# A 3125-row graph network in one program: norms, gates and attention rearranged, and own rows turned and multiplied inside the mean aggregations

## The chip, the cores and the metric

The kernel runs on one core of a Trainium2 chip, as one launch. The metric is the device time of a whole execution in microseconds (us). Before the change it is 9049.83 us, the median of three runs (9045.71 to 9049.96).

## The reference, cut to what matters

Eight sub-layers work one after the other on a matrix `x` of 3125 rows of 256 float32 values, with 50000 edges (`src`, `dst`, sorted by `dst`). Each adds its result to `x`, and each begins with a layernorm without weights:

```python
def _layernorm(x, axis=-1, eps=1e-05):
    m = jnp.mean(x, axis=axis, keepdims=True)
    v = jnp.var(x, axis=axis, keepdims=True)
    return (x - m) / jnp.sqrt(v + eps)
```

The sub-layers are: three graph convolutions; a mixture of 16 experts (top two by `x @ gate_w + gate_b`), whose result is `layernorm(x + moe) * gamma + beta`; a graph attention with 8 heads; a mixture of 8 experts (top one); a weighted graph convolution; a mixture of 8 experts of which two are used for all rows, again ending in a norm with gamma and beta; three SAGE layers; and 8 experts weighted by a softmax gate. The parts that the change touches are the norms, the gates, the attention and the SAGE layers:

```python
# attention, after k, q, v
score = jnp.einsum('ehd,ehd->eh', q[dst], k[src]) * rel_pri / sqrt_dk
attn = softmax of score over the edges of each dst
agg = jax.ops.segment_sum(v[src] * attn[:, :, None], dst, num_segments=n)
return (agg @ Wa.T + ba) * alpha + h * (1.0 - alpha)
# SAGE, three layers
agg = jax.ops.segment_sum(x[src], dst, num_segments=n) / deg
h = agg @ Wl[i] + bl[i] + x @ Wr[i]
x = relu(batchnorm(h))
```

## The kernel before, in words

The rows stand in on-chip memory as 25 groups of 128 (`G` = 25, one row per partition). `X` is the running sum, `T` the normed rows, `ACC` and `ODD` two accumulators with 264 columns a group (`AW`), `B2` (which shares memory with `ODD`) the normed rows turned, that is, with the features on the partitions. Each engine has its own instruction stream, written out by hand with semaphores; a `Fori` is a hardware loop, everything else is unrolled. Stages are separated by `nc.Block()`s, and nearly nothing of one stage runs beside another.

**Norms.** `row_stats` (L521 to L545) takes five groups at a time: five `bn_stats` (L539), five `bn_aggr` (L542), one copy (L544), each waiting for the one before. `layernorm` (L548 to L612) then forms 1/sqrt (DVE L561 to L565, ACT L587). Without `turn`, a DVE loop normalises one group a pass (L568). With `turn`, which the mixtures use, DVE normalises into a ring of two buffers (L574), ACT copies from there to `T` (L591), TensorE (PE) turns the buffer with two transposes (L602), and DVE copies the bank to `B2` (L580). `add_normed` (L1697 to L1736) adds `ACC` to `T` group by group (L1708) between the statistics, normalises in a loop (L1717), then multiplies by gamma, adds beta and adds to `X` in three operations over all 6400 columns (L1726 to L1728).

**Gates.** `gate_logits` (L1040 to L1083) stages each group's turned rows in a ring (DVE L1059), loads them into PE as weights, streams the 16 or 8 columns of the gate through them (L1077) and adds the bias by a matmul with a row of ones (L1079). DVE copies out (L1064). PE takes float32 as two passes, so each matmul has two records in the profile.

**Aggregations.** `aggregate` (L819 to L895) runs seven times. POOL gathers 128 rows per tile by an indirect DMA (L805), 416 tiles in 26 rounds of two halves of eight. ACT copies the tile indexes of the half after next (L790) when that half's last products are through. DVE builds one-hot matrices (L869), PE multiplies them with the gathered rows into one of eight banks (L849), and DVE adds the bank to `ACC` or `ODD` (L879). `attend` (L1997 to L2081) is the same with the value rows: DVE first multiplies each gathered row by its edge shares, both operands in on-chip memory (L2053), and ACT copies the shares beside the rows (L2029). `edge_scores` gathers key rows at the same rate and multiplies them with rows in a bank (L1831).

**Attention around it.** Two `fold`s (L2084, loads L2101, matmuls L2109 and L2113) prepare weights. `project` (L615 to L759) takes the 25 groups through PE: DVE stages a group (here by `plain`, L2173), PE turns it (L707), ACT copies, PE multiplies by three weights (L723), DVE adds biases (L693). Meanwhile POOL runs `keep` (L2175 to L2183) as its `aside`: three operations over 6400 columns that put the residual into `X`. After `attend` an output loop (L2191 to L2243) weighs, turns, multiplies and adds to `X`.

**SAGE.** Each layer (L2563 to L2588) stores `T` as a table, aggregates, and calls `project` with two inputs, the mean rows (L2582) and the own rows (L2585), both turned and multiplied by `wl` and `wr`, with the bias as a matmul; ACT copies the result to `ACC` (L743). `batchnorm_relu` follows.

Of the kernel before, what the change touches and what calls it, by code (L numbers as in the profile page):

```python
# [13 lines left out]
P = 128  # L14
# [3 lines left out]
KD = D // P  # L18
# [529 lines left out]
def layernorm(c, turn=False, eps=1e-5):  # L548

    nc, s = c.nc, c.s  # L550
    with ExitStack() as ctx:
        sb = c.scratch(ctx)
        stats, agg = sb("ln_stats", [P, 6 * CH], FP32), sb("ln_agg", [P, 2 * CH], FP32)
        ring = sb("ln_ring", [P, 2 * D], FP32)
        before = 3 * (G // CH) + 3
        with nc.Block() as block:
            @block.vector
            def _(v):
                ch = Chain(v, s["vec"], row_stats(c, v, stats, agg, lambda g: c.rows(c.X, g), 0))
                pair = c.stat_pair[:, :].rearrange("p (g n) -> p g n", n=2)  # L560
                ch.link(nc.vector.tensor_copy(c.mean[:, :], pair[:, :, 0]))  # L561
# [4 lines left out]
                if not turn:  # L566
                    with v.Fori(0, G) as g:
                        nc.vector.tensor_scalar(c.rows(c.T, g), c.rows(c.X, g), c.mean[:, bass.ds(g, 1)],  # L568
                                                c.rstd[:, bass.ds(g, 1)], ALU.subtract, ALU.mult).then_inc(s["vec"].sem, 1)
                else:  # L570
                    def normed(g, b):
                        v.wait_ge(s["turned"].sem, s["turned"].at(g - 1))
                        v.wait_ge(s["rows_ready"].sem, s["rows_ready"].at(g - 1))
                        nc.vector.tensor_scalar(ring[:, b * D:(b + 1) * D], c.rows(c.X, g), c.mean[:, bass.ds(g, 1)],  # L574
                                                c.rstd[:, bass.ds(g, 1)], ALU.subtract, ALU.mult).then_inc(s["vec"].sem, 1)

                    def out(g, b):
                        v.wait_ge(s["turned"].sem, s["turned"].at(g + 1))
                        dst = c.B2[:, :].rearrange("p (k n) -> p k n", k=KD)[:, :, bass.ds(g * P, P)]
                        nc.vector.tensor_copy(dst, c.bank[b][:, 0:D].rearrange("p (k n) -> p k n", k=KD))\  # L580
                            .then_inc(s["turned_out"].sem, 1)
                    per_tile(v, normed, out)

            @block.scalar
            def _(act):
                act.wait_ge(s["stats_ready"].sem, s["stats_ready"].at(1))
                nc.scalar.activation(c.rstd[:, :], c.rstd[:, :], ACT.Sqrt).then_inc(s["act"].sem, 1)  # L587
                if turn:
                    def copy(g, b):
                        act.wait_ge(s["vec"].sem, s["vec"].at(before + 1 + g))  # L590
                        nc.scalar.activation(c.rows(c.T, g), ring[:, b * D:(b + 1) * D], ACT.Copy)\  # L591
                            .then_inc(s["rows_ready"].sem, 1)
                    per_tile(act, copy, lambda g, b: None)

            @block.tensor
            def _(pe):
                if turn:
                    def turned(g, b):
                        pe.wait_ge(s["vec"].sem, s["vec"].at(before + 1 + g))
                        pe.wait_ge(s["turned_out"].sem, s["turned_out"].at(g - 1))  # L600
                        for k in range(KD):
                            last = nc.tensor.transpose(c.bank[b][:, k * P:(k + 1) * P],  # L602
                                                       ring[:, b * D + k * P:b * D + (k + 1) * P], c.ident[:, :])
                        last.then_inc(s["turned"].sem, 1)
                    per_tile(pe, turned, lambda g, b: None)
# [2090 lines left out]
```

## Time and profile before

| what | value |
| --- | --- |
| median of three runs | 9049.83 us |
| the profiled execution, its own time | 9045.67 us |
| span of the profile | 9043.9 us |
| mean granted TensorE clock | 0.725 of full speed (full is 2.4 GHz) |
| instructions in the span | 117804 |
| gathers of the seven aggregations and `attend` | 416 each |

A row of the profile has the line of the kernel, the engine, the operation, what it writes and reads, and then either start and duration (a timeline: "start us, us", with consecutive equal instructions as one row, x their number, and in brackets how long the engine had been idle and what released it) or, in a table of groups, busy time, mean ns of one instruction, the idle time before them and its releasers. A window row has its bounds and length, then for each engine busy time and number of instructions in it, the granted clock, the DMA engines' busy share and GB/s. Since instructions on an engine overlap at their ends, the pitch of a run (its length less the last instruction, by the number of the others) is less than the duration of one.

### The profile page before, as it was taken

Reading aid. Unit: us, or ns where it says so; the run is one execution under the profiler, and the core shown is the slowest. Engines: PE = TensorE matmul, PEld = TensorE weight load, DVE = VectorE, ACT = ScalarE, POOL = GpSimd, SP = SyncE. Lnnn points to the kernel's source line nnn. Section 1 sums busy time; section 2 is a strip of 40 time slices with the busy share of each in tenths; the row PEclk is TensorE's granted clock in tenths of the full one; section 3 lists DMA queues with packets and bytes.
Section 4 is the critical chain, followed back from the end, with each engine's and each line's share of the span. In section 5 each row is a group of like instructions: output and inputs, shape, how many; then the busy total and the mean of one; then the engine's idle time right before and its main releaser. Section 6 shows DMA issues by size and latency. Waiting matters only on the chain. (4 is left out here: it accounts for less than half of the span.)

```text
span 9043.9 us, 117804 instructions
## 1 busy us (share of the span) xinstructions
PE 6316.5 (70%) x20434; PEld 3812.6 (42%) x20435; DVE 4105.7 (45%) x11458; ACT 1212.9 (13%) x3476; POOL 4622.5 (51%) x4697
## 2 busy tenths in 40 slices
PE   4715878978638436745557958864887887787798
PEld 4712333333226324433336743333334334334576
DVE  6563444454520256676651035544543543543333
ACT  2200000000002102210012320011001001001233
POOL 2774767767537316747746017710772772772000
PEclk9998656555559768867776975567657667667799
DMA  0002343343327503323321533310332332331000
GB/s 28 2 2 68 105 106 103 104 105 105 80 97 226 161 27 98 104 64 91 91 48 36 156 98 105 104 34 20 105 105 48 104 105 47 106 104 35 13 13 23
DMA packets 427316, 718.02 MB, mean 79 GB/s; under 512 B 131359, under 2 KB 277874, under 8 KB 427186
## 3 DMA queue, kind: packets, MB, share of 16 engines
q0 software_dynamic: 211936, 512.30, 21.0%
q1 hardware_dynamic: 215250, 204.22, 7.4%
q8 instruction: 53, 0.87, 0.0%
q14 instruction: 77, 0.63, 0.0%
HBM read 643.62 MB, written 72.57 MB: 79 GB/s over the span
## 5 line engine op out<-in xcount | busy, mean ns | idle before, releaser
L849 PE MATMUL bank<-ag_rows,ag_hot 128*128 128x256 f32 x5824 | 3117.1, 650 | 831.0 <-DVE ag_hot L869 348.8
L849 PEld LDWEIGHTS bank<-ag_rows,ag_hot 128*128 128x128 f32 x5824 | 1361.4, 287 | 2585.0 <-issue 1059.1
L805 POOL DMA_INDIRECT ag_rows<-sage_table,ag_idx x1248 | 1183.9, 949 | 1103.5 <-ACT ag_idx L790 739.8
L805 POOL DMA_INDIRECT ag_rows<-gcn_table,ag_idx x1248 | 1184.1, 949 | 536.8 <-issue 371.2
L879 DVE TENSOR_TENSOR ACC<-ACC,bank 128x256 f32 x1456 | 609.4, 419 | 1333.0 <-PE bank L849 1178.2
L879 DVE TENSOR_TENSOR ODD<-ODD,bank 128x256 f32 x1456 | 607.8, 417 | 534.8 <-PE bank L849 533.6
L805 POOL DMA_INDIRECT at_rows<-v_table,at_idx x416 | 468.0, 1125 | 200.3 <-issue 117.6
L200 POOL DMA_INDIRECT rec_dram_dst<-out_rec,slot x391 | 425.1, 1087 | 279.6 <-DVE slot L405 160.7
L869 DVE TENSOR_SCALAR ag_hot<-iota,rec_dst 128x128 f32<-128x128 f32 x2496 | 524.0, 297 | 38.7 <-issue 37.4
L790 ACT ACTIVATE ag_idx<-rec_dst 128x4 int32 (+1 forms) x624 | 127.9, 208 | 3011.4 <-PE bank L849 2904.5
L805 POOL DMA_INDIRECT es_rows<-k_table,es_idx x416 | 395.9, 952 | 235.1 <-ACT es_idx L790 117.8
L2019 PE MATMUL bank<-at_rows,at_hot 128*128 128x264 f32 x832 | 308.1, 542 | 297.5 <-DVE at_rows L2053 297.2
L805 POOL DMA_INDIRECT ag_rows<-w_table,ag_idx x416 | 394.9, 949 | 206.4 <-issue 122.1
L200 POOL DMA_INDIRECT rec_dram_src<-out_rec,slot x391 | 376.1, 962 | 230.9 <-issue 118.7
L2019 PEld LDWEIGHTS bank<-at_rows,at_hot 128*128 128x128 f32 x832 | 222.2, 277 | 383.3 <-issue 303.0
L1591 DVE COPY rt_out<-bank 128x256 f32<-128x256 f32 x102 | 43.3, 424 | 739.6 <-PE bank L1532 739.6
L1794 PE MATMUL bank<-ODD,es_hot_t 128*128 x832 | 336.6, 503 | 18.3 <-DVE es_prod L1831 16.5
L1258 DVE TENSOR_TENSOR ex_tmp<-bank,ex_b 128x256 f32<-128x256 f32 x250 | 106.1, 425 | 465.0 <-PE bank L1201 454.0
L1238 ACT ACTIVATE ex_hid<-bank,ex_column 128x320 f32<-128x320 f32 x400 | 239.6, 599 | 445.8 <-PE bank L1189 261.0
L1176 PE MATMUL bank<-ODD,ex_w 128*128 128x320 f32 x960 | 272.4, 440 | 32.5 <-DMA ex_b<-in_L_ffn_b 19.2
L1201 PE MATMUL bank<-ex_w,ex_hid 128*128 128x256 f32 x1200 | 283.7, 386 | 2.4 <-DVE ex_tmp L1258 1.0
L1530 PE MATMUL bank<-rt_w,rt_hid 128*128 128x256 f32 x1104 | 259.8, 384 | 0.0
(431 smaller groups left out, 7939.1 us busy)
## 6 DMA issues: line engine op xcount, KB each, us to landing
rt_w<-in_L_ffn_w SPq DMA_DIRECT2D x132, 512.0 KB
rt_w<-in_L_ffn_Wd SPq DMA_DIRECT2D x36, 1024.0 KB
ag_rows<-gcn_table,ag_idx POOLq DMA_INDIRECT x1248
ag_rows<-sage_table,ag_idx POOLq DMA_INDIRECT x1248
rt_x<-L_sent SPq DMA_DIRECT2D x102, 128.0 KB
L_returned<-rt_out SPq DMA_DIRECT2D x102, 128.0 KB
sage_table<-T SPq DMA_DIRECT2D x3, 3200.0 KB
L_sent<-zeros SPq DMA_DIRECT2D x1, 8448.0 KB
```

The source lines that it names most:

```text
L200: c.nc.gpsimd.indirect_dma_start(order.dram[:, :], bass.IndirectOffsetOnAxis(ap=order.slot[:, t:t + 1], axis=0), order.records[:, t * 4:(t ...
L790: c.nc.scalar.activation(idx_ring[:, h * HALF + q * QUARTER:h * HALF + (q + 1) * QUARTER], record(c, key)[0][:, bass.ds(k * HALF + q * QUA ...
L805: nc.gpsimd.indirect_dma_start(rows[:, j * stride:j * stride + D], None, table[:, :], bass.IndirectOffsetOnAxis(ap=idx_ring[:, j:j + 1], a ...
L849: nc.tensor.matmul(c.bank[j][:, 0:D], hot[:, q * P:(q + 1) * P], rows[:, q * D:(q + 1) * D], start=True, stop=True).then_inc(s["product"]. ...
L869: ins = nc.vector.tensor_scalar(hot[:, q * P:(q + 1) * P], c.iota[:, 0:P], low[:, t], None, ALU.is_equal)
L879: nc.vector.tensor_tensor(acc, acc, c.bank[j][:, 0:D], ALU.add).then_inc(s["summed"].sem, 1)
L1176: last = nc.tensor.matmul(c.bank[bank][:, 0:HT], w1[:, (slot * KD + k) * width + f * P:(slot * KD + k) * width + (f + 1) * P], xt[:, k, ck ...
L1201: last = nc.tensor.matmul(outcome_bank(n), h(hid2, q, k, t * P, P), w2[:, (slot * nf + k) * D:(slot * nf + k + 1) * D], start=(k == 0), st ...
L1238: nc.scalar.activation(h(hid if stage == 0 else hid2, q, f, half * HT, HT), c.bank[(f * 2 + half) % 4][:, 0:HT], fn, bias=bias, scale=scale)\
L1530: nc.tensor.matmul(o, hid[:, (q * nf + k) * P:(q * nf + k + 1) * P], w2_ring[:, (r * nf + k) * D:(r * nf + k + 1) * D], start=(k == 0), st ...
L1794: nc.tensor.matmul(c.bank[4 + j % 4][:, 0:D], hot_t[:, (j % 4) * P:(j % 4 + 1) * P], c.rows(c.B2, g), start=True, stop=True).then_inc(s["p ...
L2019: nc.tensor.matmul(c.bank[j][:, 0:AW], hot[:, q * P:(q + 1) * P], rows[:, q * LINE:q * LINE + AW], start=True, stop=True).then_inc(s["prod ...
```

## The change

- `layernorm`: all 25 `bn_stats`, then all 25 `bn_aggr` straight into place, unrolled, without copies. Without `turn`, DVE normalises 14 groups and ACT 11 (a scale and a shift per row, the shift computed by one more small DVE operation). With `turn`, DVE writes `T` directly, PE turns from `T` into four banks, and ACT copies to `B2`.
- `gate_logits`: the gate is the weight, 512 turned rows are streamed at a time (7 chunks, two halves of the features each); ACT adds the bias while copying out; PE turns each group's result back with a matmul by the identity; DVE copies.
- `add_normed`: the addition of `ACC` in five chunks of five groups, statistics as above, ACT normalises all 25 groups, DVE multiplies by gamma and adds to `X` in five chunks each. Beta is added to `X` earlier (`shifted`), at the start of DVE's stream in `routed` and in `experts`.
- Attention: `keep` is gone from `project`; two DVE operations over 6400 columns take its place, one in each `fold` ahead of its wait for loads (`beside`).
- `attend`: ACT writes the shares a second time, into bank 6 or 7, and DVE weighs the rows with that copy. Products rotate over six banks.
- `aggregate` has a new argument `own`, used by the three SAGE layers: six banks for the sums; in each round after the first, PE also turns one group of `T` (two transposes into bank 6, after product 5 of the first half) and multiplies it by `wr` plus bias (into bank 7, after product 5 of the second half). ACT brings the group to a buffer, copies the turned group out of bank 6 and the result from bank 7 back to `T`, in its stream between the index copies.
- The output loop of the attention is now the function `project_add`, unchanged in its order; SAGE uses it too, with the mean rows alone, and DVE adds the product to `T` into `ACC`.

The diff, cut to its core:

```diff
 def layernorm(c, turn=False, eps=1e-5):
+                for i in range(parts):
+                    for g in range(i * CH, (i + 1) * CH):
+                        last = nc.vector.bn_stats(stats[:, g * 6:(g + 1) * 6], x3[:, g, :])
+                    last.then_inc(s["rows_ready"].sem, 1)
...
+                for g in range(mine):
+                    nc.vector.tensor_scalar(t3[:, g, :], x3[:, g, :], pair[:, g, 0:1], c.rstd[:, g:g + 1], ALU.subtract, ALU.mult)\
+                        .then_inc(s["summed"].sem, 1)
...
+                    for g in range(G):
+                        act.wait_ge(s["turned"].sem, s["turned"].at(g + 1))
+                        nc.scalar.activation(b3[:, :, g * P:(g + 1) * P], c.bank[g % 4][:, 0:D].rearrange("p (k n) -> p k n", k=KD),
+                                             ACT.Copy).then_inc(s["turned_out"].sem, 1)
...
+                    for g in range(mine, G):
+                        nc.scalar.activation(t3[:, g, :], x3[:, g, :], ACT.Identity, scale=c.rstd[:, g:g + 1],
+                                             bias=shift[:, g:g + 1]).then_inc(s["outcome"].sem, 1)
...
 def aggregate(...)
-            nc.tensor.matmul(c.bank[j][:, 0:D], hot[...], rows[...])
+            if own:
+                before = j - 5 if j >= 6 else j - 1 if j < 2 else j - 7
+            pe.wait_ge(s["summed"].sem, s["summed"].at(k * HALF + before))
+            nc.tensor.matmul(c.bank[j % banks][:, 0:D], hot[...], rows[...])
...
+                    with act.Fori(2, rounds) as i:
+                        stage(i * 2, 0, False)
+                        take(i - 2)
+                        bring(i - 1)
+                        stage(i * 2 + 1, 1, False)
+                        turn(i - 1)
+                    take(G - 1)
...
 def gate_logits(...)
+                    for k in range(KD):
+                        last = nc.tensor.matmul(c.bank[i % 2][0:width, 0:n], w[:, k * width:(k + 1) * width],
+                                                xt[:, k, i * wide:i * wide + n], start=(k == 0), stop=(k == KD - 1))
...
+                    for t in range(tiles(i)):
+                        last = nc.tensor.matmul(c.bank[2 + i % 2][:, t * width:(t + 1) * width],
+                                                across[:, i % 2 * wide + t * P:i % 2 * wide + (t + 1) * P],
+                                                c.ident[0:width, 0:width], start=True, stop=True)
...
 def attend(...)
+                    nc.scalar.activation(beside[h], part, ACT.Copy).then_inc(s["exps_ready"].sem, 1)
...
-                            w3[:, q, D:AW].unsqueeze(2).broadcast_to([P, HEADS, DK]), ALU.mult)
+                            beside[h][:, j, :].unsqueeze(2).broadcast_to([P, HEADS, DK]), ALU.mult)
...
 sage
-            project(c, [mean_rows, own_rows], [([wl, wr], bl[:, :], ("sbuf", lambda g: c.rows(c.ACC, g, D, AW)))])
+            project_add(c, mean_rows, wl, with_own)
```

## Rows read from the trace of the kernel before

**Rows 1.** The page, part 1: busy time and share of the span by engine.

```profile
PE 6316.5 (70%) x20434; PEld 3812.6 (42%) x20435; DVE 4105.7 (45%) x11458; ACT 1212.9 (13%) x3476; POOL 4622.5 (51%) x4697
```

**Rows 2.** Windows over the four norms that do not turn, added.

```profile
sum 123.26, PE 0.00 PEld 0.00 DVE 90.99 ACT 2.18 POOL 0.00; mean PE 0.00 PEld 0.00 DVE 22.75 ACT 0.55 POOL 0.00
```

**Rows 3.** Windows over the four turning norms, the first and the sum.

```profile
2467.42:2510.55 43.13, 16.72 (x50) 7.25 (x50) 31.29 (x108) 10.66 (x26) 0.00 (x0) 0.50 0.00 0
...
sum 175.23, PE 66.46 PEld 29.64 DVE 125.35 ACT 43.66 POOL 0.00; mean PE 16.61 PEld 7.41 DVE 31.34 ACT 10.91 POOL 0.00
```

**Rows 4.** Windows over both gates added, then over both `add_normed` added.

```profile
sum 78.58, PE 74.47 PEld 71.25 DVE 22.82 ACT 0.00 POOL 0.00; mean PE 37.24 PEld 35.62 DVE 11.41 ACT 0.00 POOL 0.00
...
sum 122.50, PE 0.00 PEld 0.00 DVE 104.10 ACT 2.33 POOL 0.00; mean PE 0.00 PEld 0.00 DVE 52.05 ACT 1.17 POOL 0.00
```

**Rows 5.** Windows: the attention's output loop; then the three SAGE projections added.

```profile
4648.16:4678.69 30.53, 29.54 (x150) 23.25 (x150) 19.03 (x50) 9.58 (x25) 0.00 (x0) 0.92 0.00 1
...
sum 231.23, PE 228.08 PEld 164.32 DVE 41.39 ACT 78.10 POOL 0.00; mean PE 76.03 PEld 54.77 DVE 13.80 ACT 26.03 POOL 0.00
```

**Rows 6.** Timeline of DVE at the end of the first norm.

```profile
735.26 1.73 DVE L539 BATCH_NORM_STATS2 ln_stats<-X 128x6 f32 x5 [0.53 <-DVE stat_pair L544]
737.14 0.45 DVE L542 BATCH_NORM_AGGREGATE ln_agg<-ln_stats 128x2 f32<-128x6 f32 x5
...
739.73 2.50 DVE L568 TENSOR_SCALAR T<-X,mean,rstd  x5 [0.37 <-DVE rstd L565]
```

**Rows 7.** Timeline in a turning norm: PE.

```profile
2489.95 1.34 PE L602 MATMUL bank<-ident,ln_ring 128*128 128x128 f32 x4 [0.65 <-DVE ln_ring L574]
```

**Rows 8.** Windows: late in the first gate; early in the first GCN projection.

```profile
2545.00:2560.00 15.00, 15.00 (x62) 14.25 (x61) 4.28 (x19) 0.00 (x0) 0.00 (x0) 0.50 0.00 0
...
776.00:780.00 4.00, 4.00 (x25) 3.42 (x24) 1.17 (x4) 2.40 (x8) 0.00 (x0) 1.00 0.29 98
```

**Rows 9.** Timeline of PE in a SAGE projection.

```profile
6882.81 1.03 PE L723 MATMUL bank<-wr,pj_turned 128*128 128x256 f32 x4
```

**Rows 10.** Groups by line: an operation over 6400 columns; ACT with a scale per row.

```profile
L1728 DVE TENSOR_TENSOR X<-X,T 128x6400 f32<-128x6400 f32 x1 | 6.8, 6824 | 0.0
...
L996 ACT ACTIVATE ACC<-T,dinv 128x256 f32<-128x256 f32 x25 | 10.1, 492 | 34.3 <-DVE T L989 34.3
```

**Rows 11.** Timelines of DVE and then POOL at the start of the attention's projection.

```profile
3269.55 16.80 DVE L2173 COPY pj_ring<-T 128x256 f32<-128x256 f32 x2 [0.32 <-PEq L2092]
...
3292.83 7.27 DVE L2173 COPY pj_ring<-T 128x256 f32 x1
...
3306.48 7.37 DVE L2173 COPY pj_ring<-T 128x256 f32 x1
...
3269.58 16.61 POOL L2177 TENSOR_SCALAR ACC<-T,alpha 128x6400 f32<-128x6400 f32 x1 [131.48 <-POOLq L2092]
```

**Rows 12.** Timeline of DVE in the first fold.

```profile
3250.75 0.29 DVE L2121 COPY fo_wide<-fo_b 128x256 f32<-128x256 f32 x1 [5.15 <-DMA fo_r<-in_L_gnn_rel_att]
```

**Rows 13.** Timeline of DVE at the start of the two experts' stage.

```profile
6061.83 0.42 DVE L1258 TENSOR_TENSOR ex_tmp<-bank,ex_b 128x256 f32<-128x256 f32 x1 [22.78 <-PE bank L1201]
```

**Rows 14.** The page, part 5: gathers of `attend`, then `edge_scores`; timeline inside `attend`.

```profile
L805 POOL DMA_INDIRECT at_rows<-v_table,at_idx x416 | 468.0, 1125 | 200.3 <-issue 117.6
...
L805 POOL DMA_INDIRECT es_rows<-k_table,es_idx x416 | 395.9, 952 | 235.1 <-ACT es_idx L790 117.8
...
4314.20 2.76 DVE L2053 TENSOR_TENSOR at_rows<-at_rows 128x256 f32<-128x256 f32 x8
...
4314.81 2.97 POOL L805 DMA_INDIRECT at_rows<-v_table,at_idx  x1 [0.30 <-issue]
```

**Rows 15.** A window over one SAGE aggregation round; timelines of PE and ACT near it.

```profile
6590.00:6609.95 19.95, 18.31 (x33) 8.14 (x32) 9.27 (x33) 0.80 (x4) 15.11 (x16) 0.50 0.36 104
...
6596.39 2.97 PE L849 MATMUL bank<-ag_rows,ag_hot 128*128 128x256 f32 x6 [0.54 <-DMA ag_rows<-sage_table,ag_idx]
...
6599.57 0.21 ACT L790 ACTIVATE ag_idx<-rec_dst 128x4 int32 x1 [4.64 <-PE bank L849]
```

More of the change, by code:

```diff
@@ L826, in aggregate @@
     rounds = TILES // (2 * HALF)
+    banks = 6 if own else 8
+    assert rounds == G + 1
     with ExitStack() as ctx:
@@ L831, in aggregate @@
         hot = sb("ag_hot", [P, 2 * HALF * P], FP32)
+        mine, turned = (sb(f"ag_{n}", [P, D], FP32) for n in ("mine", "turned")) if own else (None, None)
         with nc.Block() as block:
@@ L838, in _, with stage, take @@
             def _(act):
-                halves(act, lambda k, h, first: stage_index(c, act, key, idx_ring, k, h, None if first else s["product"]))
+                def stage(k, h, first):
+                    stage_index(c, act, key, idx_ring, k, h, None if first else s["product"])
+                def take(g):
+                    act.wait_ge(s["outcome"].sem, s["outcome"].at(g + 1))
+                    nc.scalar.activation(c.rows(c.T, g), c.bank[7][:, 0:D], ACT.Copy).then_inc(s["outcome_used"].sem, 1)
@@ new lines, in body @@
+                def body(k, h, first, g=None):
+                    for j in range(HALF):
+                        product(k, h, j)
+                        if own and not first and (h, j) == (0, 5):
+                            own_turn(g)
+                        if own and not first and (h, j) == (1, 5):
+                            own_product(g)
+                for h in range(2):
+                    body(h, h, True)
+                with pe.Fori(1, rounds) as i:
+                    for h in range(2):
+                        body(i * 2 + h, h, False, i - 1)
@@ L895, in aggregate @@
     s["vec"].passed(2 + clear)
+    if own:
+        for n in ("rows_ready", "turned", "turned_out", "outcome", "outcome_used"):
+            s[n].passed(G)
 def spread(row):
@@ new lines, in _ @@
+            @block.scalar
+            def _(act):
+                act.wait_ge(s["loaded"].sem, s["loaded"].at(32))
+                for i in range(chunks):
+                    act.wait_ge(s["product"].sem, s["product"].at(i + 1))
+                    act.wait_ge(s["turned"].sem, s["turned"].at(max(i - 1, 0)))
+                    n = tiles(i) * P
+                    nc.scalar.activation(across[:, i % 2 * wide:i % 2 * wide + n], c.bank[i % 2][0:width, 0:n], ACT.Identity,
+                                         bias=column[:, :]).then_inc(s["turned_out"].sem, 1)
```

436 lines of the change are left out of this document (250 added, 186 removed).

## The prediction

> **What bounds the kernel now.** The page's busy shares [rows 1] show no engine full: PE 70%, DVE 45%, POOL 51%. The program is a chain of stages, so such a share says little; I read the timeline for where one function's instructions end and the next's begin, took those times as edges of windows, and read each stage's limit from its own rows. Three kinds appear. The norms [rows 2, 3] and `add_normed` [rows 4] have DVE alone at work, or DVE, PE and ACT passing one group to and fro. The SAGE projections [rows 5] are PE's: 228.08 of 231.23 us busy. The gather stages [rows 14, 15] are POOL's: in one round of 19.95 us its 16 gathers are busy 15.11 us, and with the 0.30 us of issue before each that is the whole round. What shortens a stage of the first two kinds counts in full, since nothing of the next stage runs beside it; in the third kind only POOL's time counts, and everything else there is cover.
>
> A measurement of this kernel can tell about 0.2%, 18 us, from no change.
>
> **The norms that do not turn, four.** They take 123.26 us [rows 2]. Afterwards: five `bn_stats` take 1.73 us [rows 6], so 25 in a row 8.4 (their ends overlap); five `bn_aggr` 0.45, so 25 in 2.0. From the last `bn_aggr`'s end at 737.59 to the first normalise at 739.73 [rows 6] are 2.14 us; two copies go and a small operation comes, I keep 1.5. Then DVE does 14 groups and ACT 11 beside it. ACT with a scale per row takes 0.492 us [rows 10], 11 of them 5.4. DVE's normalise is bounded by the loop's pace, 2.50 for five [rows 6], and by that of the unrolled `bn_stats` over the same 256 columns, 0.35; I take the latter, as it is unrolled too: 4.9, below ACT's. Sum 17.3 each, 69 for four: **54 us gained** (47 by the loop's pace).
>
> **The turning norms, four.** They take 175.23 us [rows 3]. Statistics as above, without the shift: 11.7. Then PE sets the pace: two transposes a group, four took 1.34 us [rows 7], 0.63 a group between pitch and mean, 15.8 for 25, and 0.9 to enter and leave the chain: 28.4 each, 114 for four: **62 gained**. DVE's copy of the turned bank and ACT's copy of the ring are gone; the remaining copy, ACT's out of the bank, is at most the 0.492 of [rows 10] and hides under PE's 0.63. This is at the granted clock of 0.50 [rows 3]. At full clock PE would need half, and DVE and ACT would set the pace, about 0.42 a group (a DVE operation over 256 columns [rows 13]): 22 each, 24 us more gained in all (4 times 6).
>
> **The gates, two.** They take 78.58 us, with PE busy 74.47 [rows 4]. The streams become 3200 columns times two halves times two passes, which is 50 passes of 256 columns; four such took 1.03 us at full clock [rows 9], a pitch of 0.22: 11 us at full, 22 at half clock. Turning back is 25 narrow matmuls of two passes; such instructions take 15.00 us for 62 at half clock [rows 8], so 12 us, 6 if they scaled. With 2 us for the loads and the chain's ends: 36 each at half, 20 at full clock. The nearest rows differ: narrow matmuls kept PE 15.00 of 15.00 us busy and the clock stayed at 0.50; wide ones ran at 1.00 early in the GCN projection [rows 8]. By work most of the new stream is wide, so I take 26: **27 gained**, between 7 and 39.
> The Trainium skill ("TensorE: Matmul & The Clock Gate", Part 1, "What's actually happening") says that a PE that is kept busy is released to the full clock. The gate's row contradicts that for narrow matmuls, so it is not used here; by that rule the gates would take 20 each and the total would be 12 us lower.
>
> **`add_normed`, two.** 122.50 us [rows 4]. Afterwards one addition over 6400 columns in chunks, 6.83 as in [rows 10]; statistics 8.4, 2.0, 1.5; ACT's first chunk, five at 0.492, 2.5; then gamma and the addition to `X`, two passes of 6.83 by DVE, behind which ACT (12.3 for 25) stays ahead. Sum 34.9 each: **53 gained**. Beta's addition, 6.83, is moved to the head of DVE's stream. In `experts` DVE waits 22.78 us for its first bank there [rows 13]; in `routed` its first work likewise waits for the first bank of PE. Without that cover it would cost 6.8 twice. POOL's scatters in `routed` may be held up beside it, by its own 6.83 at most; they don't end that stage.
>
> **The attention's projection.** Its first two copies by DVE last 16.80 us and end with POOL's first operation, 16.61 [rows 11]; the next two last 7.27 and 7.37 under POOL's other two. A DVE operation over as many columns takes 0.42 with nothing beside it [rows 13]. With POOL's three gone: 16.80 + 7.27 + 7.37 less 4 × 0.42 is **30 gained**. PE's clock there adds or takes a few us. The DVE operations that replace them, 6.83 each, stand ahead of DVE's wait for loads in the two folds, which is 5.15 us long [rows 12]; the excess of 1.7 lies beside the fold's first eight matmuls. Without that cover, 3.4 in all.
>
> **`attend`.** Its gathers take 1125 ns in the mean, those of `edge_scores` 952 [rows 14]. The difference sits where DVE multiplies eight rows in a burst with both operands in on-chip memory, 2.76 us: the gather beside it takes 2.97 [rows 14]. In `edge_scores` DVE multiplies rows with a bank, as often, and the gathers are not lengthened. After the change one operand is in a bank, so I take 952: 416 × 0.173 is **72 gained**. Between nothing and all of it nothing is excluded; edge scores are the nearest row. ACT's second copy of the shares, twice a round, comes after the index copies and so delays no gather; ACT is nearly idle. Six banks make product 6 wait for sum 0 of its half, several gathers earlier.
>
> **SAGE.** Three projections take 231.23 us, 350 records of PE each [rows 5]. Without own rows and bias matmul, 150 records remain, in the very loop that ends the attention, 30.53 us [rows 5]. 3 × 31 is 93: **138 gained**. The work goes into the aggregations: per round two transposes (0.63 at half clock) and six passes of 256 columns (0.44 each at half clock, twice the 0.22 above), 3.3 us for PE, and three ACT copies of at most 0.5. POOL sets the round. PE is busy 18.31 of 19.95 us there [rows 15], which would leave too little; but that time includes matmuls that wait for their rows: six records took 2.97 when they had queued [rows 15], 0.99 a product, 16 of them 15.8. With 3.3 that is 19.1, just below the round. I cost it at 2 for all three: the first rounds and the last copy. If that cover is gone, see the rivals. What is late next there is the index copy on ACT, behind the own copies.
>
> **The sum.** 54 + 62 + 27 + 53 + 30 + 72 + 138 - 2 = 434. From the profiled execution's own 9045.67 us that gives 8612; the median of the runs shown lies 4 us above it, so **8616 us**.
>
> **Rivals.**
> - *Full clock.* PE is busier in the turning norms and the gates than before, and the granted clock rises: 24 + 12 us more, 8580. For it: wide matmuls at 1.00 [rows 8]. Against: the norms' transposes at 0.50 [rows 3] and the narrow ones [rows 8]. The rule cited above would have it so. Chance 0.13.
> - *`attend` does not change.* The gathers are long for another reason than DVE's second operand (the rows' data coming in, or DVE's work as such): 72 lost, 8688. For it: nothing separates the two causes inside `attend`. Against: `edge_scores`. Chance 0.10.
> - *PE becomes the bound of the own aggregations.* If its 18.31 us are real, 21.6 a round: 1.7 × 25 × 3 is 124, 8740. For it: the row as it stands [rows 15]. Against: the queued burst. Chance 0.10.
> - *The gathers wait for ACT: slower.* In the three SAGE aggregations the index copy stands in ACT's stream behind copies that wait for PE's own turns and products, and those stand in PE's stream behind products that wait for gathers. Now the copy is released 4.64 us after the one before [rows 15] and POOL never waits. Were the circle closed, each half would drain, eight products of about 1 us, before its successor's gathers start: 16 us a round, 1200 in all, 9816. It decides from 434 + 18 us, 6.0 us in each of the 75 rounds. Against: ACT has 0.80 us of work in a round [rows 15] and gets 1.5 more. Chance 0.03.
>
> **How the numbers follow.** My forecast, with terms inside their bounds, gets 0.63; with the rivals' 0.36, the rest of 0.01 is a result within 0.2%. Low: full clock and some more in the norms, 8560. High: `attend` unchanged and the loop's pace and slow gates, 8616 + 72 + 7 + 20 is 8715, say 8710. Beyond lie PE's bound and the slower case, some 0.15 with the tails. Faster by over 0.2% are all but the last rival and that rest: 0.96; same 0.01; slower 0.03.
>
> **What would show it.** Right: norms of 17 and 28 us; gates of 26 with the clock rising within them; `add_normed` of 35; no copy of the kind of L2173 over 0.5 us; gathers in `attend` at 0.95; `project_add` of 31 three times; SAGE rounds still of 19.95 us. Wrong: POOL idle on an index copy or PE's waits in the SAGE rounds; gathers of 2 to 3 us beside the weighing; clock 1.00 in the turning norms; DVE's 6400-column operations seen ahead of a late fold or a late first bank.

## The result, and the profile after

The changed kernel takes 8548.72 us, the median of four runs (8545.85 to 8559.60), beside 9049.90 for the kernel before in the same set of runs: a ratio of 0.9449, 95% interval 0.9432 to 0.9465. The profiled execution took 8545.85 us, span 8544.1, mean granted clock 0.764 in place of 0.725. I had forecast 8616 us with a range from 8560 to 8710: the sign was right, and the time lies 11 us below the range. The gain of the two profiled executions is 499.8 us where the sum gave 434, so 66 us are to be explained.

Stage by stage, from the windows of both traces (us; for several places of one kind their sum):

| part | before | after | gained | forecast |
| --- | --- | --- | --- | --- |
| turning norms, four | 175.2 | 82.4 | 92.8 | 62 |
| norms that do not turn, four | 123.3 | 66.5 | 56.7 | 54 |
| gates, two | 78.6 | 44.3 | 34.3 | 27 |
| `add_normed`, two | 122.5 | 71.8 | 50.7 | 53 |
| attention's projection | 151.8 | 115.8 | 36.0 | 30 |
| `attend` | 616.6 | 544.4 | 72.2 | 72 |
| SAGE from aggregation's end to the next stage, three | 390.8 | 251.1 | 139.7 | 138 |
| SAGE aggregations, three | 1612.4 | 1614.1 | -1.6 | -2 |
| first `routed` | 387.0 | 370.2 | 16.9 | 0 |

The turning norms account for 31 of the 66 us, the first `routed` for 17, the gates for 7 and the projection for 6. The rest of the stages differ by 2 to 3 us either way (`gcn_weights` is 2.6 longer, since its second set of matmuls was still at half clock).

The windows over the turning norms, whose last numbers before the DMA columns are the granted clock, answer to [rows 3]; the sums of the other norms and of `add_normed` to [rows 2, 4]:

```profile
2457.54:2478.46 20.92, 8.80 (x50) 7.73 (x50) 18.59 (x77) 8.41 (x26) 0.00 (x0) 0.61 0.00 0
4462.70:4482.99 20.29, 8.19 (x50) 6.75 (x50) 18.58 (x77) 9.20 (x27) 0.00 (x0) 0.75 0.00 1
5698.50:5718.71 20.21, 8.19 (x50) 6.69 (x50) 18.58 (x77) 7.89 (x26) 0.00 (x0) 0.64 0.00 0
7908.60:7929.57 20.97, 8.63 (x50) 7.48 (x50) 18.58 (x77) 8.29 (x26) 0.00 (x0) 0.61 0.01 2
```

```profile
sum 66.54, PE 0.00 PEld 0.00 DVE 60.86 ACT 24.22 POOL 0.00; mean PE 0.00 PEld 0.00 DVE 15.21 ACT 6.05 POOL 0.00
```

```profile
sum 71.84, PE 0.00 PEld 0.00 DVE 63.61 ACT 27.82 POOL 0.00; mean PE 0.00 PEld 0.00 DVE 31.80 ACT 13.91 POOL 0.00
```

The timeline inside the first turning norm from the end of the statistics on, with two windows in which the granted clock changes:

```profile
2468.71 3.64 DVE L582 TENSOR_SCALAR T<-X,stat_pair,rstd 128x256 f32<-128x256 f32 x11
...
2468.85 3.46 PE L607 MATMUL bank<-ident,T 128*128 128x128 f32 x15 [36.66 <-DVE T L582]
```

```profile
2472.00:2474.00 2.00, 2.00 (x11) 2.00 (x10) 2.00 (x8) 1.78 (x6) 0.00 (x0) 0.50 0.00 0
2474.00:2476.00 2.00, 2.00 (x18) 1.58 (x16) 2.00 (x7) 2.00 (x8) 0.00 (x0) 1.00 0.00 0
```

```profile
2473.60 4.05 PE L607 MATMUL bank<-ident,T 128*128 128x128 f32 x28
...
2473.84 4.35 ACT L592 ACTIVATE ODD<-bank 128x256 f32<-128x256 f32 x15
2473.88 2.67 DVE L582 TENSOR_SCALAR T<-X,stat_pair,rstd 128x256 f32<-128x256 f32 x8
```

PE's transposes come without a gap. The first 15 take 3.46 us, 0.23 each and 0.46 a group; this is still at half clock. From about 2474 on 28 of them take 4.05 us, 0.145 each: the granted clock is 1.00. ACT's copies run at 0.28 and DVE's normalising at 0.33 a group. At full clock DVE thus has the slowest pace of the three, but it is ahead by then: it ends at 2476.55, PE at 2477.65 and ACT at 2478.19.

In the gates the streams and the turns back alternate (answers to [rows 8], the windows first):

```profile
2492.00:2494.00 2.00, 2.00 (x4) 0.33 (x3) 0.00 (x0) 0.00 (x0) 0.00 (x0) 0.50 0.00 0
2494.00:2496.00 2.00, 2.00 (x5) 0.31 (x3) 0.00 (x0) 0.68 (x1) 0.00 (x0) 0.88 0.00 0
2496.00:2498.00 2.00, 2.00 (x12) 1.27 (x12) 0.23 (x1) 0.68 (x1) 0.00 (x0) 1.00 0.00 0
```

```profile
2490.58 5.53 PE L1133 MATMUL bank<-ODD,gl_w 128*16 128x512 f32 x8 [12.94 <-DMA gl_column<-in_L_ffn_gate_b]
2496.03 1.06 PE L1142 MATMUL bank<-ident,gl_across 16*128 16x16 f32 x8
2497.03 1.89 PE L1133 MATMUL bank<-ODD,gl_w 128*16 128x512 f32 x4
```

The first eight passes of 512 columns, two chunks, take 5.53 us; four take 1.89 at 1.00. The clock rises within the eight: it is 0.50 up to 2494, 0.88 in the mean of the next two us and 1.00 after that. So the first chunk runs at 0.50 and nearly all the rest at 1.00, and the rise comes before the first turn back, at 2496.03.

The projection, `attend` and the first `project_add` (to [rows 5, 11, 14]; the other two take 30.40 and 30.50 us), and the gathers of `attend` on the page:

```profile
3164.30:3280.12 115.82, 76.33 (x350) 59.76 (x350) 32.36 (x100) 9.60 (x26) 0.00 (x0) 1.00 0.16 57
3885.77:4430.21 544.44, 307.39 (x832) 212.66 (x832) 393.87 (x1251) 35.15 (x207) 394.78 (x416) 0.75 0.37 100
6542.30:6572.40 30.10, 29.11 (x150) 24.29 (x150) 17.24 (x50) 9.58 (x25) 0.00 (x0) 0.94 0.00 1
```

```profile
L806 POOL DMA_INDIRECT at_rows<-v_table,at_idx x416 | 394.8, 949 | 199.5 <-issue 120.0
```

A round of a SAGE aggregation with the own work in it (to [rows 15]) and the whole first aggregation, as windows; then ACT's timeline in the round, with the result taken (L845), the next group brought (L853) and an index copy (L791) close together.

```profile
6300.00:6319.95 19.95, 14.41 (x41) 7.41 (x40) 8.54 (x30) 1.79 (x7) 15.08 (x17) 0.84 0.36 102
6004.54:6541.98 537.44, 397.61 (x1032) 208.85 (x1032) 260.08 (x835) 44.85 (x175) 394.65 (x416) 0.77 0.37 102
```

```profile
6308.23 0.38 ACT L845 ACTIVATE T<-bank 128x256 f32 x1 [9.42 <-PE bank L898]
6308.51 0.41 ACT L853 ACTIVATE ag_mine<-T 128x256 f32 x1
6308.82 0.20 ACT L791 ACTIVATE ag_idx<-rec_dst 128x4 int32 x1
```

PE has more to do than before and is less busy, 14.41 us in place of 18.31, at a granted clock of 0.84 in place of 0.50. Over the whole aggregation it is 398 us at 0.77; without the own rows (e10, below) it is 447 us at 0.58. POOL's gathers keep the round: none of them waits for longer than the 0.30 us of issue.

### The profile page after: what moved, and what is told of

Read it like the earlier page. It is cut to its first block and busy times, and to the rows that moved or that the text cites. A ratio compares the mean times of both kernels' runs of the same rounds, so it can differ in the third digit from the quotient of the medians.

```text
span 8544.1 us, 114189 instructions
## 1 busy us (share of the span) xinstructions
PE 5992.5 (70%) x20290; PEld 3702.7 (43%) x20291; DVE 3966.5 (46%) x11102; ACT 1286.7 (15%) x3711; POOL 4509.9 (53%) x4694
## 5 line engine op out<-in xcount | busy, mean ns | idle before, releaser
L882 PE MATMUL bank<-ag_rows,ag_hot 128*128 128x256 f32 x5824 | 2830.4, 600 | 898.6 <-DVE ag_hot L929 310.7
L882 PEld LDWEIGHTS bank<-ag_rows,ag_hot 128*128 128x128 f32 x5824 | 1274.6, 267 | 2414.2 <-issue 1054.3
L200 POOL DMA_INDIRECT rec_dram_dst<-out_rec,slot x391 | 424.9, 1087 | 279.8 <-DVE slot L405 160.9
L806 POOL DMA_INDIRECT at_rows<-v_table,at_idx x416 | 394.8, 949 | 199.5 <-issue 120.0
L200 POOL DMA_INDIRECT rec_dram_src<-out_rec,slot x391 | 380.5, 973 | 206.5 <-issue 118.6
L791 ACT ACTIVATE ag_idx<-rec_dst 128x4 int32 (+1 forms) x624 | 127.1, 206 | 1794.2 <-PE bank L882 1693.1
```

Source lines behind the costliest of these rows:

```text
L200: c.nc.gpsimd.indirect_dma_start(order.dram[:, :], bass.IndirectOffsetOnAxis(ap=order.slot[:, t:t + 1], axis=0), order.records[:, t * 4:(t ...
L791: c.nc.scalar.activation(idx_ring[:, h * HALF + q * QUARTER:h * HALF + (q + 1) * QUARTER], record(c, key)[0][:, bass.ds(k * HALF + q * QUA ...
L806: nc.gpsimd.indirect_dma_start(rows[:, j * stride:j * stride + D], None, table[:, :], bass.IndirectOffsetOnAxis(ap=idx_ring[:, j:j + 1], a ...
L882: nc.tensor.matmul(c.bank[j % banks][:, 0:D], hot[:, q * P:(q + 1) * P], rows[:, q * D:(q + 1) * D], start=True, stop=True).then_inc(s["pr ...
```

## The experiments

Total times below are compared with the changed kernel (8548.72 us, and 8558.18 in a later set of runs) or with the kernel before in the same set. The diffs show the core of each change.

### e1: two banks in the turning norms

```diff
-   act: c.bank[g % 4] ... pe.wait_ge(turned_out, at(max(g - 3, 0)))
+   act: c.bank[g % 2] ... pe.wait_ge(turned_out, at(max(g - 1, 0)))
```

> The changed kernel with two banks in place of four in the turning norms. Theory: the four-bank norm is fast (20.2 us each) because PE is never left waiting, which gives a pace of 0.46 us a group at half clock and lets the clock rise; with two banks PE waits for ACT's copy of the group before last (0.46 for the turns, 0.42 for the copy and about 0.2 for each handing over, two groups in 1.3 us), 16 us for 25 groups, clock 0.50 throughout, norms of about 27 us each, 27 us more in all. Rival: pace and clock come from the turns being unrolled and reading T, not from the banks: norms stay at 20 to 21 us and the total within 4 us.

8574.24 us in one run. The windows over the same four norms:

```profile
2457.59:2482.45 24.86, 11.34 (x50) 5.82 (x50) 18.58 (x77) 9.83 (x26) 0.00 (x0) 0.68 0.00 0
4469.67:4496.33 26.66, 13.23 (x50) 7.09 (x50) 18.58 (x77) 11.11 (x27) 0.00 (x0) 0.62 0.00 1
5712.26:5739.39 27.13, 13.75 (x50) 7.34 (x50) 18.59 (x77) 9.82 (x26) 0.00 (x0) 0.50 0.00 0
7933.13:7960.27 27.14, 13.75 (x50) 7.35 (x50) 18.59 (x77) 9.83 (x26) 0.00 (x0) 0.50 0.01 1
```

105.8 us in place of 82.4, two of them at clock 0.50 from end to end and of 27.1 us each. Those two are near the norm that I had forecast (28.4), down to the clock. In the other two the clock rose all the same; in the first it was 1.00 from about 2474 on:

```profile
2474.00:2478.00 4.00, 3.38 (x18) 1.61 (x16) 2.59 (x9) 3.18 (x9) 0.00 (x0) 1.00 0.00 0
```

So the theory holds for the pace: with two banks PE does 18 transposes in 4.00 us at 1.00, with four it does 28 in 4.05. For the clock it holds in part: with four banks it rose in all four norms, with two in two of them, and late in the second. The rival falls.

### e2: shares in on-chip memory again

```diff
-   beside[h][:, j, :].unsqueeze(2).broadcast_to([P, HEADS, DK]), ALU.mult)
+   w3[:, q, D:AW].unsqueeze(2).broadcast_to([P, HEADS, DK]), ALU.mult)
```

> The changed kernel, except that DVE weighs the gathered rows with the shares beside them in on-chip memory again (ACT still writes the second copy, products still use six banks). Theory: DVE's second operand in on-chip memory is what lengthens the gathers: 1125 ns in the mean, attend 616 us, 72 us more in all. Rival: the gathers became shorter because of the six banks or of the stage's other timing: gathers stay at 949 ns and attend at 544 us, total unchanged.

8614.53 us (ratio to before 0.9514, 0.9498 to 0.9529), 66 us more where 72 were expected; `attend` takes 609.0 us. The gathers on the page, and a stretch of the timeline:

```profile
L806 POOL DMA_INDIRECT at_rows<-v_table,at_idx x416 | 461.2, 1109 | 197.8 <-issue 120.9
```

```profile
4199.25 3.35 POOL L806 DMA_INDIRECT at_rows<-v_table,at_idx  x1 [0.30 <-issue]
...
4199.69 2.10 DVE L2182 TENSOR_TENSOR at_rows<-at_rows 128x256 f32<-128x256 f32 x6
...
4202.91 0.95 POOL L806 DMA_INDIRECT at_rows<-v_table,at_idx  x1 [0.30 <-issue]
```

The gathers are at 1109 ns again, and the one that begins with DVE's burst takes 3.35 us where its neighbour takes 0.95. 416 × 0.160 us is 67, the whole difference, so the theory holds and the rival falls. The other 7 us of the 72 come with what was kept here (six banks, or where the bursts fall against the gathers); they were not separated.

### e3 and e4: the place of beta

e3 is the changed kernel with beta of the first mixture at the head of `add_normed`; e4 the kernel before with only this moved to the head of `routed`.

```diff
# e3, on the changed kernel
-   routed(..., before=shifted(c, beta))
+   routed(...)
+   add_normed: shifted(c, beta)(v); v.wait_ge(cleared, at(1)); add(0) ...
# e4, on the kernel before
+   routed(..., before=shifted(c, beta))
-   ch.link(nc.vector.tensor_tensor(t3, t3, wide(beta), ALU.add))
```

> The changed kernel, with beta of the first mixture added at the head of add_normed in place of the head of routed. Theory: the first routed stage became 17 us shorter (387 to 370 us) because beta's addition holds up POOL's first scatter by its whole length, so that the rows' and weights' first loads meet fewer of POOL's transfers; then routed is back at 387 us, add_normed takes 6.8 us more, 24 us more in all. Rival: routed's 17 us come from the order in which loads and stores happen to meet, not from beta: routed stays near 370 us and the total rises by 7 us.

> The kernel before, with beta of the first mixture moved to the head of routed and nothing else changed. Theory that beta's place shortens routed: 370 us there and 6.8 us less in add_normed, 9026 us in all (24 less). Rival: routed stays at 387 us, 9043 us in all (7 less).

e3: 8564.43 us (0.9461, 0.9445 to 0.9477); its `routed` takes 372.7 us, its `add_normed` 42.8 in place of 35.9. The total is 16 us more, between the 24 and the 7 expected; the two stages account for 9 of them. e4: 9045.15 us beside 9057.14 (0.9990, 0.9981 to 1.0000); `routed` 395.4, `add_normed` 53.8 in place of 60.6. The theory falls both ways: beta's place is worth its own 6.9 us, and the 17 us of `routed` do not follow it. What beta at the head of `routed` does do is hold POOL's first scatter for its whole length, 7.04 us in the changed kernel, without harm.

### e5: own work on PE three times

```diff
+   for _ in range(3):
        for k in range(KD): nc.tensor.transpose(c.bank[6] ...)
+   for _ in range(3):
        own products and bias into c.bank[7], start=True at the first
```

> The changed kernel, with PE doing each own turn and each own product of the SAGE aggregations three times over (same result). In the changed kernel PE is busy 14.41 of 19.95 us in a round at a granted clock of 0.84. Theory: PE has room, and more work raises its clock rather than the time: twice the own work is 6 us more at half clock, 3 at full; the three aggregations stay within 3 us of 537 each, total within 8 us, clock in them above 0.80. Rival (the one of the prediction): PE binds as soon as its work passes the round, 14.4 + 6 = 20.4 us and more with its waits: 0.5 to 2 us in each of 75 rounds, 40 to 150 us more.

8587.03 us in one run. The three aggregations, and POOL and ACT where a gather waits:

```profile
6013.60:6557.75 544.15, 419.80 (x1432) 255.64 (x1432) 255.15 (x835) 44.84 (x175) 396.22 (x416) 0.88 0.37 100
6658.04:7207.78 549.74, 432.83 (x1432) 262.88 (x1432) 252.97 (x835) 44.85 (x175) 395.30 (x416) 0.85 0.37 99
7308.10:7859.95 551.85, 432.63 (x1432) 263.99 (x1432) 253.70 (x835) 44.85 (x175) 395.65 (x416) 0.86 0.37 99
```

```profile
6064.60 0.94 POOL L806 DMA_INDIRECT ag_rows<-sage_table,ag_idx  x1 [1.25 <-ACT ag_idx L791]
```

```profile
6063.03 0.38 ACT L848 ACTIVATE T<-bank 128x256 f32 x1 [14.85 <-PE bank L903]
6063.31 0.41 ACT L856 ACTIVATE ag_mine<-T 128x256 f32 x1
6063.62 0.20 ACT L791 ACTIVATE ag_idx<-rec_dst 128x4 int32 x1
```

The aggregations grow by 7, 12 and 14 us, at 0.85 to 0.88 of clock in place of 0.76 to 0.77: the theory (within 3 us) falls, and the rival's lowest estimate, 40 in all, is near the 33 measured. Of twice the own work, 6 us at half clock in each of 75 rounds, most did not come through. What did are ten rounds in the three stages in which an index copy stood behind `take` and `bring`, as in the rows above (POOL waits 1.25 us for L791), 11 us in all beyond the issue, and a longer drain after the last gather (20.5, 25.6 and 25.2 us in place of 17.3 to 18.9), 17 in all. So the wait for index copies that I had named as the slower rival is there, and the own work as the change has it stays clear of it.

### e6: 128 rows a stream in the gates

```diff
-   at_once = 4
+   at_once = 1
```

> The changed kernel with 128 turned rows a stream in the gates instead of 512. Theory: what raised the clock in the gates is that PE is kept at work on streams that are wide enough, 128 columns being enough as in the turning norms: the gates end at 22 to 27 us each with the clock at 1.00 in their later part, total up to 10 us more. Rival: 128 columns between narrow turns back count as little as the 16 columns of before: clock 0.50 throughout, 35 to 38 us each, 26 to 32 us more in all.

8603.20 us in one run; gates of 40.6 and 38.8 us. A window late in the first, and PE's timeline there:

```profile
2495.00:2525.00 30.00, 30.00 (x122) 18.51 (x121) 3.50 (x20) 7.15 (x20) 0.00 (x0) 0.50 0.00 1
```

```profile
2500.46 1.03 PE L1133 MATMUL bank<-ODD,gl_w 128*16 128x128 f32 x4
2501.42 0.60 PE L1142 MATMUL bank<-ident,gl_across 16*128 16x16 f32 x2
```

PE is busy 30.00 of 30.00 us by its records, whose ends the profile models, and the clock does not leave 0.50. The rival holds, and goes further than I had put it: these gates are as slow as those of before, although their streams have eight times the columns. The total rises by 54 us, of which the gates are 35 and the first `routed` 10. Streams of 512 with the same turns back between them had the clock at 1.00 from the second chunk on. But there the clock rose before the first turn back, which came 5.5 us after the first stream had begun, while here it comes after 1.8 us. So what decides between 128 and 512, the width or the stretch without turns, is not shown by these runs.

### e7: the residual on POOL again

```diff
-   fold(..., beside=...)   # both
+   project(c, [plain], ..., aside=keep)
```

> The changed kernel with the residual of the attention put back on POOL beside the projection, and DVE's two operations gone from the folds. Theory: the projection (115.8 us) loses what it gained, DVE's first four copies at 16.8, 7.3 and 7.4 us and PE at half clock between them: 150 us, total 34 to 37 more; the folds get no faster by more than 2 us, since DVE's operations lay within the wait for the loads. Rival: with the other stages changed the copies are hidden differently and the projection stays below 130 us.

8587.87 us in one run; from the projection's start to `edge_scores` 152.2 us in place of 115.8. DVE at its start:

```profile
3164.71 16.80 DVE L2310 COPY pj_ring<-T 128x256 f32<-128x256 f32 x2 [0.32 <-PEq L2226]
...
3188.36 6.91 DVE L2310 COPY pj_ring<-T 128x256 f32 x1
...
3202.02 7.01 DVE L2310 COPY pj_ring<-T 128x256 f32 x1
```

16.80, 6.91 and 7.01 us, much as in [rows 11]; and the two folds take 25.6 us where they took 25.2 with DVE's operations in them. The theory holds: 36 us, and the cover in the folds is real. Of the 36, 30 are the copies; the other 6 are PE, which at 1.00 from the first group on has no three groups at half clock.

### e8: the new norms on the kernel before

```diff
-   def layernorm(...)   # of before
+   def layernorm(...)   # of the change
```

> The kernel before with the new layernorm alone (all eight places). Theory: 14 us for each of the four that do not turn and 23.6 for each that turns, 150 us less in all, 8900 us. Routed, the first, is looked at besides: if the norms are behind its 370 to 376 us, it is there here too and the total is 8885; if not, 387 to 395.

8898.65 us (0.9824, 0.9807 to 0.9840), 158 below before's 9056.21 in the same set, where 150 was expected: the norms are worth the same alone as with the rest, 16.6 and 20.4 to 20.9 us each. `routed` took 394.4.

### e9: the old gates, and e10: the old SAGE layers, in the changed kernel

```diff
# e9
+   def gate_logits(...)   # of before
# e10
-   aggregate(c, table, "dst", own=(wr, bl[:, :])); project_add(c, mean_rows, wl, with_own)
+   aggregate(c, table, "dst"); project(c, [mean_rows, own_rows], [([wl, wr], ...)])
```

> The changed kernel with the gates of before. Theory: the gates lose 17 us each, 34 in all, clock 0.50 in both; the first routed stage, 370 to 380 us with the new gates and 387 to 395 in every kernel with the old ones, does not follow them, since it computes from the same choices: it stays at 370 to 380 us. Total 34 more. Rival: the new gates are what shortens the first routed stage as well: 387 to 395 us there, total about 50 more.

> The changed kernel with the SAGE layers of before (own rows in the projection, eight banks in the aggregations). Theory: three projections of 77 in place of 30 us, 46 us each, and the aggregations half to one us shorter each: 135 us more in all. Rival: own rows inside the aggregations cost the gathers more than that: the aggregations drop by over 3 us each and the total rises by less than 128.

e9: 8614.99 us (0.9511, 0.9495 to 0.9527). The gates are at 39.8 and 39.0 us, clock 0.50, so the new ones are worth 34 us. e10: 8714.41 us (0.9620, 0.9604 to 0.9636). Its first aggregation and projection:

```profile
6037.73:6575.53 537.80, 447.29 (x832) 196.22 (x832) 262.73 (x835) 20.80 (x100) 394.42 (x416) 0.58 0.38 102
6575.85:6653.20 77.35, 76.73 (x350) 55.10 (x350) 13.79 (x50) 25.69 (x74) 0.00 (x0) 0.95 0.00 0
```

Three projections of 77 us in place of 30, 141 us; and aggregations of 537.6 to 537.8 where the changed kernel has 537.0 to 538.4: the own rows cost the gathers nothing that can be told, and e10's rival falls. Both totals are higher than expected, 57 to 66 us in place of 34 and 156 to 166 in place of 135. They are 15 to 32 us more than the undone part explains, and nearly all of that is the first `routed`, which took 400.3 and 393.1 us. So in e9 the theory misses there and its rival is nearer; but in e10, which has the new gates, `routed` was as long before anything that had been altered was reached.

### e11 and e14: the sort of the edges

The sort has the same pair as `attend`: POOL scatters records (L200) while DVE compares two operands in on-chip memory (L376, 1.23 us for eight tiles, and once L483, 10.8 us). e11 replaces the first by eight comparisons with a scalar per row, e14 the second as well.

```diff
-   one_hot(k, h, s["b_hot"])                        # tensor_tensor, 128x1024
+   for j in range(CB):
+       last = nc.vector.tensor_scalar(half(hot, h, P)[:, j * P:(j + 1) * P], c.iota[:, 0:P],
+                                      lo_k[:, bass.ds(k * CB + j, 1)], None, ALU.is_equal)
# e14 besides
-   tensor_tensor(mine, hi broadcast, iota broadcast, ALU.is_equal)   # 128x10192
+   for g in range(BINS): tensor_scalar(mine[:, g, :], hi[:, :], c.iota[:, g:g + 1], None, ALU.is_equal)
```

> The changed kernel with what the attend run teaches carried to the sort of the edges: there POOL's scatters (1087 ns in the mean, 958 at best) run beside a DVE comparison of two operands in on-chip memory (1.23 us for eight tiles), which becomes eight comparisons of one operand with a scalar per row, as the aggregations have them. Theory: the scatters beside them fall to 0.96 us, 40 us less from the start to the first norm, total 35 to 45 us less. Rival: what holds the scatters is not the second operand but DVE's writing, or the longer DVE work (8 times 0.2 in place of 1.23 us a chunk) holds up the slots: no gain, total within 5 us or more.

> The sort with one-source comparisons, and its one comparison over 10192 columns with both operands in on-chip memory (10.8 us, beside which one scatter took 10.4 us) cut into 26 comparisons of one operand with a scalar per row. Theory: the long scatter goes as well, the first norm starts 39 to 41 us earlier than in the changed kernel (682 us in place of 722), and the total is 35 to 42 us below the changed kernel's in the same round. Rival: the 26 pieces hold POOL as long as the one: first norm at 690 us, 28 to 33 us below.

e11: 8533.42 us (0.9424, 0.9409 to 0.9440), 25 below the 8558.18; the first norm starts at 690.7 us in place of 721 to 723. Both are less than the 40 expected: the long comparison was left, and the scatter beside it still takes 10.37 us. e14: 8512.03 us (0.9407, 0.9394 to 0.9420), first norm at 682.5, 46 us below the changed kernel's 8558.18 in the same set (0.9452, 0.9439 to 0.9465); some 7 of the 46 lie in the first `routed`. Timelines of the changed kernel (run again) and of e14 at the same place, POOL and DVE, and the scatters on both pages:

```profile
295.47 1.99 POOL L200 DMA_INDIRECT rec_dram_dst<-out_rec,slot  x1 [0.30 <-issue]
```

```profile
295.40 1.23 DVE L376 TENSOR_TENSOR hot<-iota_b,lo_b 128x1024 bf16<-128x1024 bf16 x1 [0.35 <-issue]
```

```profile
295.64 0.96 POOL L200 DMA_INDIRECT rec_dram_dst<-out_rec,slot  x1 [0.31 <-issue]
296.90 1.06 POOL L200 DMA_INDIRECT rec_dram_dst<-out_rec,slot  x1 [0.30 <-issue]
```

```profile
296.07 1.66 DVE L389 TENSOR_SCALAR hot<-iota,lo_k 128x128 bf16<-128x128 f32 x8 [0.45 <-issue]
```

```profile
L200 POOL DMA_INDIRECT rec_dram_dst<-out_rec,slot x391 | 423.9, 1084 | 279.6 <-DVE slot L405 161.1
```

```profile
L200 POOL DMA_INDIRECT rec_dram_dst<-out_rec,slot x391 | 385.1, 985 | 280.1 <-DVE slot L409 162.4
```

A comparison of 1.23 us with two operands makes the scatter beside it 1.99 us; the eight with one operand take 1.66 us, longer, and the scatter 1.06. In e14 no scatter of the sort takes over 1.63 us. The rivals (DVE's writing or its longer work; 26 pieces that hold POOL as long as one) fall. e14 beats both kernels.

### e12 and e13: both kernels again, unaltered

> The changed kernel once more, unaltered. Theory: the first routed stage differs from execution to execution (370 to 400 us over the profiles so far, with either kind of gates), and the 17 us by which it was shorter in the first profile is no part of the change: any value from 370 to 400 us, all other stages within 2 us of the first profile. Rival: the changed kernel has it at 370 to 380 us each time and 393 and 400 us in the variants came with what was undone there.

> The kernel before once more, unaltered. Theory: its first routed stage lies in the same 370 to 400 us as that of the changed kernel. Rival: 387 us or more again, as in all four profiles with the norms or the attention of before.

e12: 8558.18 us, `routed` 380.4. e13: 9048.50, `routed` 389.1. Over all profiles the first `routed` took:

| kernel | us |
| --- | --- |
| before, and with beta moved, new norms, once more | 387.0, 395.4, 394.4, 389.1 |
| changed, once more | 370.2, 380.4 |
| changed with e1, e2, e3, e5, e6, e7, e11, e14 | 372.8, 376.5, 372.7, 379.9, 380.1, 373.3, 378.9, 372.9 |
| changed with the old gates (e9), the old SAGE (e10) | 400.3, 393.1 |

Every execution moves the same 87.06 MB there, at 217 to 235 GB/s. The same kernel differs by 10 us from one profile to the next. The two values, 380.4 and 389.1, fit theory and rival alike, so the two runs separate nothing. The changed kernels lie mostly below the others, but e10 has the new gates, norms and beta and is at 393. No part of the change has been found that the 17 us follow, and the cause stays open.

## Why the prediction was wrong, point by point

**The turning norms** are the step that failed: "two transposes a group, four took 1.34 us [rows 7], 0.63 a group between pitch and mean ... This is at the granted clock of 0.50". The term was mis-sized by 31 us, in two ways. The row of four [rows 7] is two groups with a handing over in it, in a chain where PE was busy 16.7 of 43 us; it is the time of a pair that waits, not PE's pace. Unstalled at half clock the pace is 0.46. And the clock of 0.50 was that of a PE that waited; with four banks it rose to 1.00 within the train in all four norms, which I had named as a sign of being wrong. e1 gives the waits back and comes near the forecast: 24.9 to 27.1 us, 0.50 throughout in half of them. Had the clock stayed, 50 transposes at 0.23 would have taken 11.5 us and the norm, by this estimate, about 23, so of the 8 us a norm the pace is some 5 to 6 and the clock the rest.

**The gates** were forecast at 26 us with the clock rising within them, and took 22: the turns back came out at 0.13 us each at full clock, where I had 0.12 to 0.25. The Trainium skill ("TensorE: Matmul & The Clock Gate", Part 1, "What's actually happening") says that activity releases the throttled clock. That rule, which I had set aside, would have given 20 and was nearer here; but e6 has a PE that its records show busy all the time at 0.50, and so has [rows 8].

**The rival "full clock"** was the case that came true in these two terms. I gave it 8580 and 0.13, held back by the rows of transposes and narrow matmuls at 0.50; those in the norms had been rows of an engine that waited. Its price for a norm, 22, was still high against the 20.2 to 21.0 measured: in a train DVE and ACT take 0.33 and 0.28 a group, where I had the 0.42 of a single operation.

**The projection**: the copies went as forecast, 30 us (e7); that PE "adds or takes a few us" was 6 more. **`routed`**: I had given it nothing; 17 us are there between the two profiles, and their cause is open. Without them the time would lie inside the range, so that it lies below is in part chance; e12, with `routed` at 380, is still 2 us below.

**Right were** the terms that rest on a neighbouring stage of the same kernel: `attend` (72.2 for 72, by `edge_scores`; e2 shows that some 66 of it are the operand), SAGE's projections (139.7 for 138, by the attention's loop; e10), the own work hidden under the gathers (1.6 us for 2, and nothing that can be told beside e10), the other norms (57 for 54) and `add_normed` (51 for 53; ACT's 25 take 12.4 us and DVE sets the end). The moved operations are covered as said: beta (e3, e4) and the residual in the folds (e7).

**PE as the bound of the own aggregations** did not come, and for another reason than I gave. I had found 19.1 of 19.95 us at half clock; the round shows 14.41, since the clock went up with the work. e5 shows how near the limit is: three times the own work costs 33 us, a third of it by the late index copies of the slower rival and half by the longer drain.

## What to carry to other kernels

A duration read inside a chain of waits is not an engine's pace: look for a row in which the same instruction runs in a long unbroken train, and ask what buffers would make it do so. When a change takes PE's waits away, carry the full-clock price as a likely case and not as a tail, and look for the clock in the windows after. And where POOL issues gathers or scatters back to back, look through DVE's instructions beside them for those with two operands in on-chip memory: moving one operand to a bank, or using a scalar per row, gave some 66 us in `attend` (e2) and 40 in the sort.

## What the runs showed of the hardware that I had not expected

- The clock rose in a train of transposes alone (0.50, then 28 in 4.05 us at 1.00), and did not in 30.00 us of unbroken streams of 128 columns into 16 outputs and turns back (e6, 0.50), while streams of 512 columns with the same turns between them had it at 1.00 from the second chunk on.
- More work on PE made it less busy: with the own rows a SAGE round went from 18.31 us busy at 0.50 to 14.41 at 0.84, and a whole aggregation from 447 us at 0.58 (e10) to 398 at 0.77.
- A DVE instruction with both operands in on-chip memory holds POOL's gather or scatter beside it until it, or the burst that it is part of, has ended: 3.35 us for 0.95 (e2), 1.99 for 0.96 in the sort, 7.04 beside beta's addition. The Trainium skill ("SBUF — State Buffer", "Who interferes with whom") says that such an instruction contends with an instruction of GpSimd (here POOL) that reads this memory, and that one with at most one such operand, outside the two-port modes, does not. POOL's gathers and scatters read their indexes there, and e2 and e14 agree with both halves, with bf16 operands too.
- Times of the kernel before lay between 9038.10 and 9067.61 us in one set; its first `routed`, in which PE waits for loads, differed by 2 us between two profiles of it, and by 10 between two of the changed kernel.
